# Four fused transformer layers on 8 cores: the experts of both token tiles in one loop, key copies on another engine, and the search of the near gates moved into the far part

### What is the reference?

```python
# x (4, 512, 128), ctx (4, 154, 128)
x = x + L0_xattn(layernorm(x), ctx)        # softmax(x @ ctx.T) @ ctx
x = x + L0_ffn(layernorm(x), ...)          # 8 experts, two best by token
x = x + L1_xattn(layernorm(x), ctx, ctx, mask, ...)   # 16 heads of 8
x = x + L1_ffn(layernorm(x), ...)          # ternary weights, convolution, silu
x = x + L2_xattn(layernorm(x), ...)        # linear attention
x = x + L2_ffn(layernorm(x), ...)          # 8 experts, the best one
x = x + L3_xattn(layernorm(x), ctx, ...)   # 16 heads, rmsnorm of q and k
x = x + L3_ffn(layernorm(x), ...)

def L0_ffn(x, wg1, bg1, wg2, w_in, w_out):
    logits = gelu(x @ wg1 + bg1) @ wg2
    probs = softmax(logits)
    gates = the two largest of probs, in place, zeros elsewhere
    h = gelu(einsum('nd,edh->enh', x, w_in))
    return einsum('ne,end->nd', gates, einsum('enh,ehd->end', h, w_out))
```

### What was edited?

TensorE and ScalarE run one loop of 16 steps, eight for the far part and eight for the near part, in place of two loops, so the first near expert goes up beside the last far one. The near transposes, router and logits are placed beside far experts 0, 1 and 2. The near logits leave through a bank of ScalarE. VectorE's search of the near gates is cut in pieces and placed beside far experts 3, 4 and 6, and the near exponentials on GpSimd come right after the far ones, before the masks. The natural keys KBN of layer 1 are made by ScalarE, in 16 activations spread over far experts 4 to 7 and near experts 0 to 3, in place of one operation on GpSimd. The products for layer 3's keys move from far expert 6 to near expert 2, with VectorE's first work on them; the halo sum, the far queries and the weight sums move one or two experts later.

```diff
@@ -360,7 +361,7 @@
 
         def hidden_of(n, n_cols):
 
-            return HTF[:, n, :] if n < 2 * NE else HT[:, n % NHT, 0:n_cols]
+            return HTF[:, n, :] if n < 2 * NE else HT[:, (n - 2 * NE) % NHT, 0:n_cols]
 
         a_no, v_no = {}, {}
 
@@ -501,37 +502,41 @@
                 b = open_v("wsum")
                 mm(b[:, 0:2], ones_row[:], wsum[:, 0:2]).then_inc(dve_filled, 1)
 
-            def l0_ffn(s, beside):
-                norm_t(1, s)
-                if s == FAR:
-                    keep_warm(2)
+            def router(s):
                 wait_a("XT", 1, s)
-                wait_loaded(pe, "l0_0")
                 b = open_a("GT", s)
                 mm(b[0:32, 0:COLS[s]], w["wg1"], XT[s][:, 0:COLS[s]]).then_inc(act_filled, 1)
-                base = s * 2 * NE
-
-                def up(e):
+
+            def logits(s):
+                wait_a("GT", s)
+                b = (open_v if s == FAR else open_a)("l0_logits", s)
+                mm(b[:, 0:NE], GT[s][:, 0:P], w["wg2"])
+                mm(b[:, NE:2 * NE], GT[s][:, P:2 * P], w["wg2"]).then_inc(dve_filled if s == FAR else act_filled, 1)
+
+            def l0_ffn(beside):
+
+                def up(n):
+                    s, e = divmod(n, NE)
                     for i, (a, _) in enumerate(L0_CHUNKS):
-                        if s == 0 and e == a:
+                        if n == a:
                             wait_loaded(pe, f"l0_{i}")
                     for k in range(2):
-                        expert_up(base + 2 * e + k, s, w_in[e][:, k * P:(k + 1) * P])
-
+                        expert_up(2 * n + k, s, w_in[e][:, k * P:(k + 1) * P])
+
+                norm_t(1, FAR)
+                keep_warm(2)
+                wait_loaded(pe, "l0_0")
+                router(FAR)
                 up(0)
-                if s == NEAR:
-                    halo_sum()
-                wait_a("GT", s)
-                b = open_v("l0_logits", s)
-                mm(b[:, 0:NE], GT[s][:, 0:P], w["wg2"])
-                mm(b[:, NE:2 * NE], GT[s][:, P:2 * P], w["wg2"]).then_inc(dve_filled, 1)
-                for e in range(NE):
-                    if e + 1 < NE:
-                        up(e + 1)
-                    beside(e)
-                    expert_down(base + 2 * e, [w_out[e][:, k * D:(k + 1) * D] for k in range(2)], s)
-                    if s == FAR and e in (4, NE - 1):
-                        halo_down(e // J - (e == 4))
+                logits(FAR)
+                for n in range(2 * NE):
+                    s, e = divmod(n, NE)
+                    if n + 1 < 2 * NE:
+                        up(n + 1)
+                    beside(n)
+                    expert_down(2 * n, [w_out[e][:, k * D:(k + 1) * D] for k in range(2)], s)
+                    if n in (4, NE - 1):
+                        halo_down(n // J - (n == 4))
 
 
             def kv_products(a):
@@ -818,23 +823,30 @@
 
 
             def beside_l0_far(e):
+                if e == 0:
+                    norm_t(1, NEAR)
+                if e == 1:
+                    router(NEAR)
+                if e == 2:
+                    logits(NEAR)
                 if e == 3:
                     k_transposes(0)
-                if e == 6:
-                    kv_products(1)
 
             def beside_l0_near(e):
                 if e == 1:
+                    halo_sum()
+                if e == 2:
+                    kv_products(1)
                     queries_norm(0, FAR)
-                if e == 2:
+                if e == 3:
                     queries(0, FAR)
                 if e == 4:
                     natural_scores(0, FAR, 0, 1)
                     halo_scores()
                 if e == 5:
-                    weight_sums()
                     natural_scores(0, FAR, 1, 3)
                 if e == 6:
+                    weight_sums()
                     halo_maxima()
                     natural_scores(0, FAR, 3, 4)
                 if e == 7:
@@ -984,8 +996,7 @@
             keep_warm(4)
             l0_out(NEAR)
             pe.wait_ge(consts_bf, 1)
-            l0_ffn(FAR, beside_l0_far)
-            l0_ffn(NEAR, beside_l0_near)
+            l0_ffn(lambda n: beside_l0_far(n) if n < NE else beside_l0_near(n - NE))
             attention1()
             keep_warm(3)
             k_transposes(1)
@@ -1071,24 +1082,29 @@
                 ins = act.activation(o, i, ACT.Gelu) if bias is None else act.activation(o, i, ACT.Gelu, bias=bias)
                 ins.then_inc(act_free, 1)
 
-            def l0_ffn(s, beside):
-                norm_t(1, s)
+            def router(s):
                 b = bank("GT", s)
-                if s == 0:
-                    wait_loaded(act, "l0_0")
                 if s == NEAR:
                     act.activation(GT[s][:], b[0:32, 0:2 * P], ACT.Gelu, bias=w["bg1"]).then_inc(act_free, 1)
                 else:
                     act.activation(GT[s][:, 0:P], b[0:32, 0:P], ACT.Gelu, bias=w["bg1"])
                     halo = b[0:32, P:P + HR].rearrange("p (o t) -> p o t", o=1).broadcast_to([32, P // HR, HR])
                     act.activation(GT[s][:, P:2 * P].rearrange("p (o t) -> p o t", t=HR), halo, ACT.Gelu, bias=w["bg1"]).then_inc(act_free, 1)
+
+            def logits_near():
+                drain(("l0_logits", NEAR), lg[NEAR][:, 0].rearrange("p t e -> p (t e)"), first(2 * NE))
+
+            def l0_ffn(beside):
+                norm_t(1, FAR)
+                wait_loaded(act, "l0_0")
+                router(FAR)
                 for k in range(2):
-                    hidden(s * 2 * NE + k, COLS[s])
-                for e in range(NE):
-                    if e + 1 < NE:
+                    hidden(k, COLS[FAR])
+                for n in range(2 * NE):
+                    if n + 1 < 2 * NE:
                         for k in range(2):
-                            hidden(s * 2 * NE + 2 * (e + 1) + k, COLS[s])
-                    beside(e)
+                            hidden(2 * (n + 1) + k, COLS[(n + 1) // NE])
+                    beside(n)
 
             def weight_sums(k):
 
@@ -1201,11 +1217,13 @@
                 for i in range(s + 1):
                     drain(("ZT", s, i), ZT[s][:, :, i * P:(i + 1) * P], lambda b: b[:].bitcast(BF16)[:, 0:FF].rearrange("p (k c) -> p k c", k=NH))
 
-            def keys_natural(a):
-                act.wait_ge(act_free, a_no["KTC", a] + 1)
-                for h in range(H):
+            def keys_natural(a, first=0, end=H):
+                if first == 0:
+                    act.wait_ge(act_free, a_no["KTC", a] + 1)
+                for h in range(first, end):
                     ins = act.activation(KBN[a][:, h, :], KTC[a][:].bitcast(F32), ACT.Identity, scale=w["ind16"][:, h:h + 1])
-                ins.then_inc(kbn_ready, 1)
+                if end == H:
+                    ins.then_inc(kbn_ready, 1)
 
             def linear_attention():
                 for s in QUERY:
@@ -1317,16 +1335,37 @@
                 l3_relu(1)
 
             def beside_l0_far(e):
+                if e == 0:
+                    norm_t(1, NEAR)
+                if e == 1:
+                    router(NEAR)
+                if e == 2:
+                    logits_near()
                 if e == 3:
                     k_transposes(0)
+                    wait_loaded(act, "consts")
+                if e == 4:
+                    keys_natural(0, 0, 2)
+                if e == 5:
+                    keys_natural(0, 2, 3)
+                if e == 6:
+                    keys_natural(0, 3, 4)
+                if e == 7:
+                    keys_natural(0, 4, 6)
 
             def beside_l0_near(e):
-                if e in (0, 3):
-                    weight_sums(e // 3)
+                if e == 0:
+                    keys_natural(0, 6, 8)
                 if e == 1:
+                    keys_natural(0, 8, 11)
+                if e == 2:
                     norm_t(2, FAR)
-                if e == 2:
+                    keys_natural(0, 11, 13)
+                if e == 3:
                     queries_back(0, FAR)
+                    keys_natural(0, 13, H)
+                if e in (4, 5):
+                    weight_sums(e - 4)
 
             act.wait_ge(pool_setup, 1)
             for v in QN[:2]:
@@ -1381,11 +1419,6 @@
                 pool.tensor_scalar(MN[:], masks_raw[:, 0:a].bitcast(U8).rearrange("p (t c) -> p t c", c=C), BIG, -BIG, ALU.mult, ALU.add)
                 pool.tensor_scalar(MT[:], masks_raw[:, a:b].bitcast(U8), BIG, -BIG, ALU.mult, ALU.add)
                 pool.tensor_scalar(ML[:], masks_raw[0:CR, b:b + MT_WORDS].bitcast(U8), BIG, -BIG, ALU.mult, ALU.add).then_inc(mask_ready, 1)
-
-            def keys_natural(a):
-                pool.wait_ge(act_free, a_no["KTC", a] + 1)
-                pool.tensor_tensor(KBN[a][:], KTC[a][:].bitcast(F32).rearrange("p (o c) -> p o c", o=1).broadcast_to([P, H, C]),
```

(67 more changed lines are left out.)

### What did one profiled run look like?

One profiled execution on the slowest core, in us unless ns is written; L12 is line 12 of the kernel. 1 busy time (PEld: TensorE's weight loads), 2 busy tenths in 40 slices (PEclk: granted clock), 3 DMA queues, 4 the chain that ended last, 5 costly groups with the idle time before them and its releaser, 6 DMA issues.

```text
span 169.0 us, 3797 instructions; the slowest of 8 cores (167.8 to 169.0 us)
## 1 busy us (share of the span) xinstructions
PE 159.9 (95%) x1336; PEld 130.2 (77%) x1336; DVE 123.6 (73%) x465; ACT 91.3 (54%) x244; POOL 58.2 (34%) x103
## 2 busy tenths in 40 slices
PE   7988999899899999999999999999999898999994
PEld 7757888588677865575677899978988796776993
DVE  5776684677967978974757996779568799835782
ACT  4346462355247651076556758459056764877581
POOL 6311598069901895012001000311316715301340
PEclk9999999999999999999999999999999999999999
DMA  4899995000000000000000000000000000000001
GB/s 59 190 309 294 218 342 234 8 2 0 0 4 2 0 4 0 0 0 0 4 0 0 6 0 0 19 0 17 4 0 0 0 6 0 0 4 0 0 4 31
DMA packets 3394, 7.43 MB, mean 44 GB/s; under 512 B 416, under 2 KB 2224, under 8 KB 3248
## 3 DMA queue, kind: packets, MB, share of 16 engines
q1 hardware_dynamic: 3056, 7.06, 14.8%
q10 hardware_dynamic: 320, 0.14, 0.5%
HBM read 6.93 MB, written 0.13 MB: 42 GB/s over the span
## 4 chain that ended last, share of the span: by engine, by line
PE 66%; DVE 14%; ACT 5%; DMA 4%; POOL 4%; issue 3%; SPq 1%; POOLq 1%; DVEq 0%; ACTq 0%
PE act_bank L410 34%; PE dve_bank L410 23%; PE act_bank L414 6%; DMA pack_consts<-in_consts 4%; PE dve_bank L414 3%; DVE CV L1892 2%; POOL lg L1449 2%; POOL rstd L1375 1%; DVE stats L1567 1%; DVE XN L1588 1%; DVE X L1662 1%; DVE mv L1572 1%; SPq L1008 1%; ACT QS L1047 1%; POOL pack_l L1428 1%
## 5 line engine op out<-in xcount | busy, mean ns | idle before, releaser
L410 PE MATMUL act_bank<-ones_row 128*128 128x128 f32 x308 | 42.9, 290 | 1.0 <-POOL ones_row L1457 1.0
L410 PEld LDWEIGHTS act_bank<-ones_row 128*128 128x128 f32 x308 | 39.7, 203 | 1.4 <-POOL ones_row L1457 1.0
L1375 POOL TENSOR_TENSOR rstd<-mv,mhalf 128x1 f32<-128x1 f32 (+2 forms) x21 | 13.2, 630 | 78.7 <-DVE mv L1572 78.7
L410 PE MATMUL act_bank<-XT,pack_l 128*128 128x144 f32 (+4 forms) x92 | 19.1, 330 | 0.8 <-ACT XT L1047 0.8
L1132 ACT ACTIVATE probs_or_hidden<-act_bank 128x512 f32<-128x512 f32 (+4 forms) x36 | 15.0, 473 | 5.9 <-PE act_bank L410 5.7
L1071 ACT ACTIVATE probs_or_hidden<-act_bank 128x144 f32<-128x144 f32 (+1 forms) x32 | 10.3, 336 | 13.5 <-PE act_bank L410 13.1
L1796 DVE TENSOR_REDUCE QN<-dve_bank 128x3 f32<-128x462 f32 (+1 forms) x30 | 15.6, 573 | 1.3 <-PE dve_bank L410 1.1
L410 PEld LDWEIGHTS act_bank<-XT,pack_l 128*128 128x128 f32 (+1 forms) x92 | 13.2, 187 | 3.0 <-ACT XT L1047 1.3
L1662 DVE SCALAR_TENSOR_TENSOR X<-dve_bank,GATE,X 128x128 f32<-128x128 f32 x40 | 13.2, 346 | 3.0 <-PE dve_bank L410 2.0
L410 PE MATMUL dve_bank<-pack_l,probs_or_hidden 128*128 128x128 f32 (+1 forms) x128 | 14.6, 278 | 0.0
L410 PE MATMUL act_bank<-QS,KBM 128*128 128x128 f32 (+2 forms) x64 | 13.2, 313 | 0.4 <-ACT QS L1047 0.2
(11 more groups left out here) (306 smaller groups left out, 344.2 us busy)
## 6 DMA issues: line engine op xcount, KB each, us to landing
pack_l<-in_l SPq DMA_DIRECT2D x2, 768.0 KB, 10.8
pack_l2f<-in_l2f SPq DMA_DIRECT2D x1, 1024.0 KB, 19.3
pack_l<-in_l SPq DMA_DIRECT2D x1, 648.0 KB, 17.5
pack_l<-in_l SPq DMA_DIRECT2D x1, 640.0 KB, 20.2
pack_l<-in_l SPq DMA_DIRECT2D x1, 532.5 KB, 7.8
pack_l1f<-in_l1f SPq DMA_DIRECT2D x1, 512.0 KB, 12.9
rows<-in_rows SPq DMA_DIRECT2D x1, 460.0 KB, 13.9
pack_l<-in_l SPq DMA_DIRECT2D x1, 264.0 KB, 14.5
```

The lines of the kernel that those rows point to most:

```text
L410: return pe.matmul(o, lhs, rhs, start=start, stop=stop, **k)
L1375: pool.tensor_tensor(rstd[:, n, 0:k], mv[:, n, 0:k, 1], mhalf[:, 0:k], ALU.pow).then_inc(norm_rstd, 1)
```

### How fast was the old version?

| | |
|---|---|
| time before, median of 3 | 171.46 us (170.14 to 172.23) |
| the profiled execution's own time | 170.74 us |
| its span on the slowest core | 169.0 us |
| TensorE (PE) busy | 159.9 us, 95% |
| VectorE (DVE) busy | 123.6 us, 73% |
| ScalarE (ACT) busy | 91.3 us, 54% |
| GpSimd (POOL) busy | 58.2 us, 34% |
| share of the chain that ended last | PE 66%, DVE 14%, ACT 5%, DMA 4%, POOL 4% |
| granted TensorE clock, all cores | 0.999 to 1.000 |

### What was predicted before the run?

TensorE was taken to bound the kernel; gains of 0.5, 0.6 and 0.9 us, with 0.3 us charged and 0.3 us added, made 2.0 us: 171.46 - 2.0 = 169.5 us, range 167.8 to 171.4.

### Faster or slower?

Faster: a run takes 0.51% less time than it did.

| | before | changed |
|---|---|---|
| time, median | 170.2 us (170.01 to 173.99, 16 runs) | 169.45 us (169.18 to 169.72, 16 runs) |
| span of the slowest core | 169.0 us | 167.9 us |
| PE / DVE busy | 159.9 / 123.6 us | 159.3 / 123.8 us |
| ACT / POOL busy | 91.3 / 58.2 us | 96.5 / 53.8 us |

The ratio is 0.9949, 95% interval 0.9934 to 0.9964: faster by 0.5%, about 0.87 us by the ratio (the two medians differ by 0.75 us), well under half of the 2.0 us forecast. More runs put the time before at 170.2 us, not the 171.46 us of three runs. So the forecast time, 169.5 us, was met by luck: the starting point was 1.26 us too high and the forecast gain about as much too large.

A forecast was written before the change was run, and what follows sets the result against it.

The forecast's parts named there:

- the 2.0 us of the sum: Forecast total gain: 0.5 and about 0.6 us at the turn, 0.9 us before QHX, 0.3 us charged, 0.3 us added elsewhere.
- TensorE's waits at the turn from far to near experts: Between far and near experts on TensorE: 0.5 us for ScalarE's copy plus about 0.6 us for the near router's start, gained.
- the wait for QHX, 1.00 us on the weight load: TensorE's wait before 44.32 us: near gates move about 10 us ahead, QHX comes in time, 0.9 us gained.
- The two items of my sum: TensorE's lost time at the far-to-near turn, 0.5 plus about 0.6 us, and its wait for QHX, 0.9 us.
- layer 3's key work only changes place: Layer 3's key work, moved by the change, was said only to change place; no gain or cost was given.
- ScalarE's 6.6 us of copies fit into its idle time: ScalarE, busy 21.80 of 44 us, takes 16 copies of 413 ns; they fit but can delay a hidden activation now and then.
- What is gained by the first halo score carries to the end: What is gained by 46 us carries on, since TensorE stays the chain through attention: 171.46 - 2.0 = 169.5 us.
- The way to a slower time that I named: Late natural keys hold up first natural scores and ScalarE's copies hold activations; TensorE waits 4 to 5 us: 174.5 us; slower by over 2% 0.04.

### Why the predicted gain was more than twice too large, and the predicted time right

The cause of the measured gain. The change made the kernel faster by 0.5% (169.45 us against 170.2, ratio 0.9949, interval 0.9934 to 0.9964), because it takes the near exponentials and the search of the near gates out of a serial chain on VectorE and GpSimd that ends in QHX (the halo queries, masked to each head), for which TensorE waits. From the halo sum to the end of QHX this chain was 11.2 us before and is 8.8 us after, 2.4 us shorter. It also starts later: from the far logits to the halo sum it was 14.9 us and is 16.6 us, since the near logits, the second products of near expert 0 and the first of experts 1 and 2 now stand ahead of the halo sum on TensorE as well, and layer 3's products behind it. 2.4 - 1.7 = 0.7 us, which is what the first halo score came earlier (25.45 us after the far logits instead of 26.16) and, within 0.2 us, what the whole kernel gained. No run moved the near gates alone. But the kernel that runs all experts in one loop on TensorE and leaves the near gates where they were took 171.17 us, while two that have them early and give back another part of the change each (layer 3's key work, or the natural keys on ScalarE) took 169.81 and 170.01 us.

The forecast time of 169.5 us was right by luck. It was 171.46 - 2.0; the kernel before really takes 170.2 us, and the gain was 0.75 to 0.87 us. The two errors, 1.26 us and about 1.2 us, cancel.

How much there was to gain. From the far logits to the first halo score TensorE carries out the same 191 matmuls in both kernels: in 26.16 us before, in 25.45 after, and in 24.73 us, with no matmul waiting, when, besides, the grouped keys were held back until QHX was made. So the kernel before lost about 1.4 us there (1.20 us of it in the two waits that its matmuls show, 0.47 and 0.73), and the 2.0 us of the sum were not to be had.

Point by point:

- Step: TensorE's waits at the turn from far to near experts are 1.1 us (0.5 for ScalarE's copy, 0.6 for the start of the near router) and are gained. Mis-sized, by a misread row: of the six matmuls from 31.02 us only two are the router's, the other four are already near expert 0, and the next experts at 33.49 us are expert 1. The matmuls show one wait there, of 0.47 us, and are busy 14.43 of the 14.90 us from the far logits to the halo sum; no row shows the other 0.6. Wrong also as a gain of its own: with the turn alone hidden, near gates and keys left as they were, the kernel took 171.17 us, 0.5% slower than before. The halo sum came 1.1 us later after the far logits, and behind it the chain kept nearly its length (11.0 us, against 11.2). Here hiding the turn paid only together with the other parts.
- Step: the wait for QHX, 1.00 us on the weight load, falls by 0.9 us. Mis-sized twice: weight loads overlap matmuls, and the matmul behind this load waited only 0.73 us; and 0.38 us of it stayed (0.65 on the weight load), a gain of 0.35. The two items of my sum were not independent either: with the turn alone hidden the wait for QHX was 0.73 us as before, and another of 0.63 us, for the far norm, came ahead of it.
- Step: layer 3's key work only changes place. This is the step that failed most plainly, as it was put at nothing. Moved, it stands in the chain ahead of QHX and runs beside the grouped keys on GpSimd. Two of its operations went from 0.27 and 0.18 us to 1.12 and 0.72 us, together 1.4 us more, where the wait left over was 0.38 us on the matmul and 0.65 on the weight load. With GpSimd's grouped keys held back until QHX was made, and nothing else changed, the two took 0.27 and 0.18 again, QHX 0.43 instead of 0.61, the wait vanished and the kernel took 168.92 us, ratio 0.9916 (0.9882 to 0.9949).
- The place of the layer 3 products on TensorE was an asset I had not seen: with them and their first work back in the far part the kernel took 169.81 us, 0.36 us more than the changed one, as the halo sum came 1.2 us later behind them and TensorE then waited 0.78 us for the far norm with nothing to fill it.
- Step: ScalarE's 6.6 us of copies fit into its idle time. Right: with the natural keys made by GpSimd again, behind the near gates and ahead of the masks, TensorE's waits for hidden activations were the same (0.6 us of weight load in two waits) and the kernel took 170.01 us, not less than 169.45. What the move is worth was missing from my sum. It is a condition of the rest: with GpSimd making these keys in one operation beside the near gate search, a gate step took 4.31 us instead of 0.17 and the kernel 174.3 us. In its profiled execution TensorE waited 2.1 us behind this step, and on two cores, whose granted clock then fell to 0.50, the first halo score came 1.1 us later than on the other six.
- What is gained by the first halo score carries to the end: right: the changed kernel and the five others that were run moved by -1.4 to +3.3 us up to that score and by -1.3 to +4.1 us in the time.
- The way to a slower time that I named, natural keys (KBN) late for the first natural scores, did not happen: no wait for KBN is shown in this stretch of the changed kernel.

How GpSimd and VectorE stretch each other, as the rows show it: the VectorE operation lasts until the GpSimd one beside it has ended (a gate step started at 26.00 and lasted 4.31 us, beside a GpSimd operation of 4.30 us started at 25.98). The Trainium skill, "SBUF — State Buffer", section "Who interferes with whom", states the rule: the two share a pair of SBUF ports as an exclusive lock, taken by a VectorE instruction with two SBUF inputs against a GpSimd one that reads SBUF, or by one in a mode that uses both ports, and the later one blocks until the first ends. The trace agrees for the squares (two inputs, 1.12 us) and for QHX (two inputs, 0.43 to 1.19 us). The scaling of msk (one input, 0.72 us instead of 0.18) would agree if it ran in such a mode, which no row shows. Expert sums, which read one input from PSUM, kept 0.35 us beside the same kind of GpSimd operation (at 27.13 us in the kernel before, beside the 4.31 us one), which agrees too.

### What carries over to other kernels?

Before adding up waits of TensorE, take the matmul's wait and not that of its weight load, and check by the weight loads which matmuls a merged row holds. Before adding up two waits of one engine, ask whether the second is the end of a chain on other engines that the first one starts; if it is, only what lets the chain start earlier or makes it shorter counts. When work on VectorE is moved, look at what GpSimd does at its new place: small operations with two SBUF inputs can cost four times as much there (1.12 us instead of 0.27), or 25 times (4.31 instead of 0.17). A piece of independent matmul work beside a wait is worth its place, so price both where it goes and what it leaves.

### What did the runs show of the hardware that was not expected?

Not every GpSimd operation that reads SBUF held VectorE. Beside the grouped keys or the natural keys, VectorE operations with two SBUF inputs were held to the end (1.12 and 4.31 us). Beside the exponentials, a GpSimd power of 2.90 us on 16 columns that also reads two SBUF inputs, the gate steps of the kernel before, which came after it, took 0.22 and 0.17 us:

```profile
36.13 2.90 POOL L1449 TENSOR_TENSOR lg<-euler,lg 128x16 f32<-128x16 f32 x1 [1.20 <-DVE lg L1645]
36.16 0.22 DVE L1634 TENSOR_TENSOR lg<-lg,gm 128x16 f32<-128x16 f32 x1
36.41 0.17 DVE L1635 TENSOR_TENSOR lg<-lg,pack_consts 128x16 f32<-128x16 f32 x1
```

The rule stated above speaks of the whole instruction; here the measurement decides: this operation did not hold VectorE. Why (that it has read its few columns early) is only a guess and was not tried.
